# Attention mask added in PSUM, low parts of the rotated queries on GpSimd, second-layer weights loaded later

## The diff under test

The transposed scores get the mask in PSUM from one more matmul a unit, of an identity and a mask of -1e30; GpSimd's masking goes, and TensorE waits for the exps themselves. The low parts of the rotated queries are made by GpSimd, between its sums. The second-layer weights are loaded by SyncE's queue ahead of the fourth tile's rows, and no longer by ScalarE's queue at the start of the stage.

```diff
+                made(g.affine_select(out=causal_t[:, :, :], in_=causal_t[:, :, :], compare_op=ALU.is_ge, fill=-1e30,
+                                     base=0, pattern=[[0, 4], [1, P]], channel_multiplier=-1))
...
-                def mask(b, a):
-                    exps, = counts(pool, UNITS * b.idx + 3 * a + 3)
-                    pool.wait_ge(consts_made, NCONSTS)
-                    wait(pool, exp_done, exps)
-                    for k, tile in enumerate((p0[:, 4 * a:4 * a + 4, 0:P], p1[:, 4 * a:4 * a + 4, :])):
-                        ins = g.affine_select(out=tile, in_=tile, compare_op=ALU.is_ge, fill=fill0, base=0,
-                                              pattern=[[0, 4], [1, P]], channel_multiplier=-1)
-                        ins.then_inc(masked, 1)
+                def q_lo(b, n):
+                    wait(pool, r_hi_made, 4 * b.idx + n + 3)
+                    if n == 0:
+                        wait_parts_free(pool, b)
+                    g.tensor_tensor(parts[:, b.par, 1, 1, 2 * n:2 * n + 2, :],
+                                    rope_sum[:, n].rearrange("p (g t) -> p g t", g=2),
+                                    parts[:, b.par, 1, 0, 2 * n:2 * n + 2, :], ALU.subtract).then_inc(q_lo_made, 1)
...
                     if b := at(3):
                         rstd_kv_of(b)
-                    if b := at(-1):
-                        mask(b, 2)
                     if b := at(-2):
                         rstd1_of(b)
+                    if b := at(2):
+                        q_lo(b, 1)
                     if b := at(3):
                         rope_sum_of(b, 0)
-                    if b := at(-1):
-                        mask(b, 3)
...
-                    if b := at(0):
-                        mask(b, 0)
...
-                    if b := at(0):
-                        mask(b, 1)
+                    if b := at(3):
+                        q_lo(b, 0)
                     if b := at(3):
                         rope_sum_of(b, 3)
...
-                        if s == 11 and (b := at(3)):
-                            q_lo(b, 0)
-                        if s == 2 and (b := at(2)):
-                            q_lo(b, 1)
...
-                            ins = t.matmul(bank[:, k * T:(k + 1) * T], ks[:, h, 0:P], qs[:, h, :], start=True, stop=True)
+                            t.matmul(bank[:, k * T:(k + 1) * T], ks[:, h, 0:P], qs[:, h, :], start=(k == 0), stop=False,
+                                     skip_group_check=True)
+                        ins = t.matmul(bank.rearrange("p (h t) -> p h t", h=2)[:, :, 0:P], identb[:, :],
+                                       causal_t[:, 0:2, :], start=False, stop=True, skip_group_check=True)
...
-                            ins = t.matmul(bank[:, k * P:(k + 1) * P], ks[:, h, P:T], qs[:, h, P:T], start=True, stop=True)
+                            t.matmul(bank[:, k * P:(k + 1) * P], ks[:, h, P:T], qs[:, h, P:T], start=(k == 0), stop=False,
+                                     skip_group_check=True)
+                        ins = t.matmul(bank, identb[:, :], causal_t[:, :, :].rearrange("p a t -> p (a t)"),
+                                       start=False, stop=True, skip_group_check=True)
...
-                    pe.wait_ge(masked, b.idx * 8 + 4 * half + 4)
+                    pe.wait_ge(exp_done, b.idx * UNITS + 6 * half + 6)
...
                 def step(at):
+                    if (b := at(4)) and b.idx == 3:
+                        sp.dma_start(w2_sb[:, :, :, :], w2.rearrange("e (c p) d -> p e c d", p=P)).then_inc(w2_in, 16)
                     if (b := at(4)) and b.idx == 5:
...
-                act.dma_start(w2_sb[:, :, :, :], w2.rearrange("e (c p) d -> p e c d", p=P)).then_inc(w2_in, 16)
                 act.wait_ge(w1_in, 16 * (E // 2))
```

More of the change, by code:

```diff
@@ L31 @@
 NWEIGHTS = 14
-NCONSTS = 20
+NCONSTS = 22
 E = 8
@@ L144, in attention @@
         causal = sb("causal", [P, 4, P], BF16)
+        causal_t = sb("causal_t", [P, 4, P], BF16)
         neghalf = sb("neghalf", [P, 2], F32)
@@ L254, in attention @@
         exp_done = sem("exp_done")
-        masked = sem("masked")
         pv_done = sem("pv_done")
@@ L362, in _ @@
                 made(g.memset(causal[:, :, :], 0.0))
+                made(g.memset(causal_t[:, :, :], 0.0))
                 made(g.memset(v_aug[:, :, :, :, :], 0.0))
@@ L446, in scatter @@
                             in_=x1[:, b.slot, k, r], in_offset=None).then_inc(scattered[b.slot], 16)
-                fill0 = g.to_reg(0.0)
                 def step(at):
@@ L724, in rope @@
                                         table[:, :].unsqueeze(1).broadcast_to([P, 2, T]), ALU.mult).then_inc(done, 1)
[L726 to L730, removed]
                 def norm(b):
```

## What the kernel has to compute

```python
# x: (32, 256, 128); 16 heads, 8 content and 32 rotary dimensions each
q = jnp.concatenate([q_content, q_rope], axis=-1)
k = jnp.concatenate([k_content, k_rope], axis=-1)
scores = jnp.einsum('bhqd,bhkd->bhqk', q, k) * scale
scores = jnp.where(causal[None, None], scores, jnp.float32(-jnp.inf))
attn = jax.nn.softmax(scores, axis=-1)
out = jnp.einsum('bhqk,bhkd->bhqd', attn, v)
...
x = _layernorm(x + attention(x))
# 8 experts, the best two of each token
h = jax.nn.gelu(jnp.einsum('td,ndh->tnh', xt, w1) + b1, approximate=False)
out_all = jnp.einsum('tnh,nhd->tnd', h, w2) + b2
...
x = _layernorm(x + ffn(x))
```

## The kernel as it stood

| | before |
|---|---|
| median of three runs | 1201.45 us |
| profiled execution, its own time | 1206.66 us |
| its span in the trace | 1204.9 us |
| TensorE matmuls busy | 926.0 us (77%) |
| VectorE busy | 859.5 us (71%) |
| ScalarE busy | 697.7 us (58%) |
| GpSimd busy | 863.7 us (72%) |
| mean granted TensorE clock | 0.918 |

### One profiled run, no edit

The page is one execution under the profiler, slowest core; times in us unless marked ns, Lnnn a source line. Parts: engine busy times, 40 slices in busy tenths (PEclk is TensorE's granted clock), DMA queues, the critical chain, the costliest instruction groups (busy, mean ns, idle before and its releaser), DMA issues. The chain is left out here.

```text
span 1204.9 us, 31498 instructions
## 1 busy us (share of the span) xinstructions
PE 926.0 (77%) x9667; PEld 755.3 (63%) x9760; DVE 859.5 (71%) x2010; ACT 697.7 (58%) x1684; POOL 863.7 (72%) x1029
## 2 busy tenths in 40 slices
PE   2689888888787888878888888887039999999500
PEld 2467666666665666656666666565039999999500
DVE  5789899999998999989999999964332111111175
ACT  2356656556555565555565656554057777777376
POOL 5667678887776777868877887755518777778575
PEclk9999889999998999989999999997569999999855
DMA  1656345544553443535434553430383232222365
GB/s 51 146 108 122 80 96 129 121 99 90 117 120 92 114 94 93 124 91 129 99 90 116 124 111 89 102 86 28 126 190 81 80 87 83 82 82 64 100 185 166
DMA packets 141342, 126.13 MB, mean 105 GB/s; under 512 B 13312, under 2 KB 109840, under 8 KB 141168
## 3 DMA queue, kind: packets, MB, share of 16 engines
q1 hardware_dynamic: 129024, 100.74, 36.1%
q0 software_dynamic: 8640, 17.97, 4.8%
q10 hardware_dynamic: 3504, 5.28, 1.6%
HBM read 32.23 MB, written 24.31 MB: 47 GB/s over the span
## 5 line engine op out<-in xcount | busy, mean ns | idle before, releaser
L546 ACT ACTIVATE p<-ps_exp 128x512 f32<-128x512 f32 x384 | 229.9, 601 | 226.8 <-PE ps_exp L996 154.4
L395 POOL TENSOR_TENSOR rope_sum<-rope_cos,rope_sin 128x512 f32<-128x512 f32 x128 | 162.8, 1273 | 68.2 <-DVE rope_sin L722 63.8
L678 DVE TENSOR_REDUCE row_max<-ps_max 128x2 f32<-128x512 f32 x256 | 173.9, 680 | 28.6 <-PE ps_max L975 28.2
L410 POOL TENSOR_SCALAR_AFFINE_SELECT p<-p 128x512 f32<-128x512 f32 x256 | 175.1, 708 | 22.1 <-ACT p L546 21.8
L1295 POOL DMA_INDIRECT y_dram<-ys,xs x142 | 139.0, 979 | 47.3 <-issue 42.2
L1457 DVE TENSOR_TENSOR ys<-ps_y,b_sb 128x256 f32<-128x256 f32 x71 | 30.2, 425 | 196.8 <-PE ps_y L1530 195.7
L444 POOL DMA_INDIRECT xs_dram<-x,row_no x128 | 129.5, 1012 | 32.9 <-issue 31.2
L1530 PE MATMUL ps_y<-w_sb,hid 128*128 x1136 | 138.5, 275 | 1.2 <-ACT hid L1351 1.2
L1530 PEld LDWEIGHTS ps_y<-w_sb,hid 128*128 128x128 f32 x1136 | 132.3, 192 | 2.4 <-issue 1.7
L1351 ACT ACTIVATE hid<-ps_h,b_sb 128x256 f32<-128x256 f32 x284 | 111.6, 475 | 13.5 <-PE ps_h L1519 13.4
L973 PE MATMUL ps_max<-k_stack,q_stack 120*128 120x256 f16 x512 | 102.3, 282 | 17.0 <-issue 7.5
(11 more groups left out here) (188 smaller groups left out, 2324.9 us busy)
## 6 DMA issues: line engine op xcount, KB each, us to landing
k_stack<-parts SPq DMA_DIRECT2D x96, 256.0 KB
q_stack<-parts SPq DMA_DIRECT2D x96, 256.0 KB
xs<-xs_dram SPq DMA_DIRECT2D x71, 132.0 KB, 2.3
y<-y_dram SPq DMA_DIRECT2D x32, 256.0 KB, 3.4
k_stack<-parts SPq DMA_DIRECT2D x96, 64.0 KB
q_stack<-parts SPq DMA_DIRECT2D x96, 64.0 KB
x_in<-x SPq DMA_DIRECT2D x32, 128.0 KB, 5.4
x_res<-x SPq DMA_DIRECT2D x32, 128.0 KB, 5.2
```

The costliest lines, as they stand in the source:

```text
L395: g.tensor_tensor(rope_sum[:, s], rope_cos[:, s], rope_sin[:, s], ALU.add).then_inc(sum_done, 1)
L410: ins = g.affine_select(out=tile, in_=tile, compare_op=ALU.is_ge, fill=fill0, base=0, pattern=[[0, 4], [1, P]], channel_multiplier=-1)
L546: a.activation(dst, ps_exp[:, u % 2], ACT.Exp, scale=SCALE).then_inc(exp_done, 1)
L678: v.tensor_reduce(row_max[:, 1, h:h + 2], ps_max[:, u % 2].rearrange("p (h t) -> p h t", h=2), AX.X, ALU.max).then_inc(max_done, 1)
```

## Expected

VectorE set the pace before; TensorE's need, 22.9 us a batch, would become the larger, with 0.8 of waits making 23.7. Gains of 43 us over 29 batches and 2 from the weights' load gave 1156 us, range 1128 to 1186.

## On the chip

Faster: a run takes 4.5% less time than it did.

The kernel after takes 1148.83 us (median of four runs, 1145.53 to 1149.36) against 1201.53 us before: a ratio of 0.9545 with a 95% interval of 0.9513 to 0.9578. The profiled execution of after spans 1147.1 us, 57.8 us less than that of before, which was itself some 5 us longer than the median of its kernel.

What follows compares the result with a forecast made beforehand.

Steps and rivals of the forecast that it cites:

- VectorE's relief by the two subtractions: Attention stage: moving two 1.119 us subtractions per batch off VectorE was to save it 2.2 us a batch.
- The relief by the masks: Attention stage: VectorE's SBUF operations, stretched while GpSimd works, were to give back 0.5 us a batch.
- TensorE's price: Attention stage: the added mask products were to cost TensorE 1.9 us a batch, raising its need from 21.0 to 22.9.
- estimated waits: Attention stage: TensorE's remaining waits on the order of VectorE's work, put at 0.8 us a batch.
- Batches of 23.7 us: Attention stage: a batch was to take about 23.7 us, gaining 1.5 us over about 29 full batches, 43 us.
- The weights' load: Start of the experts: three tiles' rows ahead of the second-layer weights may bring 2 us, TensorE then waiting for those weights.
- The way to a slower kernel: Attention: added products delay the next maxima on in-order TensorE, VectorE waits; 25.6 us a batch, about 1211 us; slower 0.08.

## Review

### Why the prediction held in its sum and missed in its main term

The prediction said 1156 us within 1128 to 1186, and 1148.8 was measured. That VectorE is relieved and TensorE pays came out, but most of the relief came from another place than it said. That the total lies so near is partly luck: misses of opposite sign met in it. A batch below is the time from one batch's end to the next in the even part of the attention stage.

**The main cause.** GpSimd's masking operations lengthened VectorE's operations on SBUF, and VectorE set the pace. With the mask moved to TensorE alone, and VectorE doing the very same instructions, the kernel took 1153.4 us where it had taken 1201.4, and VectorE's busy time for a batch fell from 24.2 to 21.6 us. With the same masking operations put back on a tile that nobody reads it took 1199.5 us, and VectorE was busy 23.9 us a batch. So neither a wait for the masks' results nor the TensorE clock made the difference (from 400 to 700 us the granted clock was 0.99, almost all at 2.4 GHz, in both of these runs). The timeline of before shows one such place, a comparison of VectorE with both inputs in SBUF (start us, duration, engine, line):

```profile
442.06 1.22 POOL L410 TENSOR_SCALAR_AFFINE_SELECT p<-p 128x512 f32<-128x512 f32 x2
...
443.25 1.15 POOL L401 TENSOR_TENSOR parts<-rope_sum,parts 128x512 f16<-128x512 f32 x1
443.39 2.39 DVE L768 TENSOR_TENSOR above<-score 128x128 f32<-128x128 f32 x1
444.37 1.26 POOL L395 TENSOR_TENSOR rope_sum<-rope_cos,rope_sin 128x512 f32<-128x512 f32 x1
```

and this is the same place with the mask on TensorE alone:

```profile
441.00 1.16 POOL L404 TENSOR_TENSOR parts<-rope_sum,parts 128x512 f16<-128x512 f32 x1 [0.90 <-ACT parts L473]
...
441.91 0.69 DVE L665 TENSOR_REDUCE row_max<-ps_max 128x4 f32<-128x512 f32 x1 [0.32 <-remote]
...
442.12 1.27 POOL L398 TENSOR_TENSOR rope_sum<-rope_cos,rope_sin 128x512 f32<-128x512 f32 x1
...
442.52 1.01 DVE L752 TENSOR_TENSOR above<-score 128x128 f32<-128x128 f32 x1
```

In both, the comparison ends some 0.15 us after GpSimd's last operation: 445.78 after 445.63, 443.53 after 443.39. GpSimd's subtraction and sum run back to back in both. Before, two masks stood ahead of them, the comparison began 0.14 us after the start of the subtraction, and it sat through both. Without the masks the subtraction is over when the comparison begins, and it sits through the sum alone. That gives 1.3 of the 2.5 us. Much of the rest comes from small operations that no longer meet a mask, as the product that finds a token's places (642 ns before, 181 without masks). The row maximum beside the comparison reads PSUM and keeps its 0.69 us while GpSimd works.

How a mask holds VectorE directly is seen on the product that normalises keys and values, with both inputs in SBUF, first beside masks that nobody reads and then beside memsets of the same length in their place:

```profile
448.60 1.31 POOL L417 TENSOR_SCALAR_AFFINE_SELECT idle_tile<-idle_tile 128x512 f32<-128x512 f32 x2
...
449.55 0.44 DVE L707 TENSOR_TENSOR kvn<-qkv,rstd_kv 128x64 f32<-128x64 f32 x1
```

```profile
435.22 1.32 POOL L417 MEMSET idle_tile<- 128x720 bf16 x2
...
436.18 0.21 DVE L704 TENSOR_TENSOR kvn<-qkv,rstd_kv 128x64 f32<-128x64 f32 x1
```

Beside masks it ends 0.08 us after the second one; beside memsets it ends 0.15 us before it. The Trainium skill, on its page "SBUF — State Buffer", section "Who interferes with whom", says that a VectorE instruction with two SBUF inputs contends with a GpSimd instruction that reads SBUF and not with one that only writes it. By that rule masks exchanged for memsets of the same length should free such operations, and the traces agree: this product took 210 ns in the mean with memsets, 413 with masks, and the kernel 1174.3 us against 1199.5. The memsets are not free, though, as the kernel took 1153.4 us with neither: they still delay GpSimd's own subtractions and sums into VectorE's operations, and the comparison took 2.27 us with them. And a VectorE operation with a single input in SBUF waited for them too: the conversion of the row numbers took 603 ns, 386 with masks and 0.17 us where GpSimd left it alone.

**VectorE's relief by the two subtractions, put at 2.2 us a batch: missed.** This is the step that failed. Moved to GpSimd alone, with the masks left there, they made the kernel slower, 1211.1 against 1201.4 us: batches took 24.5 us where they had taken 24.6, and the first one was done 5.9 us later. With the masks gone from GpSimd they are worth 0.4 us a batch, 22.4 against 22.8. Their mean of 1.12 us was in part waiting for GpSimd: of the two in a batch one takes 0.68 us and the other 1.55. And once they are on GpSimd, its next sum and its masks meet other operations of VectorE: the flags that mark a token's two experts began at 441.70 us, 0.1 us into such a sum, and ended with it, at 442.91. They rose from 600 to 1145 ns in the mean, and the two tests behind them, which tell the first expert from the second, from 162 to 659 each.

**The relief by the masks, estimated at 0.5 us a batch: far too low.** It was 2.5 us of VectorE's busy time. The estimate took the stretching of one comparison as a small matter; it was the largest thing the change had to give. Together the two wrong terms gave VectorE about the right need, 21.6 us a batch against 21.2 measured (278.1/300 of 22.9 us). That is luck.

**TensorE's price, put at 1.9 us a batch on top of 21.0: too high.** The time of a batch was summed from this need, 22.9 us, and 0.8 us of estimated waits. With the whole change TensorE was busy 281.1/300 of 22.9 us, 21.4, and idle 1.4. The products themselves were not far off: issued a second time they added 1.4 us to its busy time. So its other work takes some 0.9 us less than before; the granted clock, 0.99 for 0.97, would give 0.4 of that by an estimate (a fiftieth of 20.9 us), and the rest stays open. While VectorE set the pace the products, together with the wait for the masks that they do away with, cost nothing (1199.5 us with them and with GpSimd's masking time, 1203.5 before, on the same chip). Once TensorE was nearly full, issuing them twice cost 0.75 us a batch and 25 us in all.

**Batches of 23.7 us, 29 of them, 43 us.** Measured were 22.9 us in the mean from 400 to 700 us, and 62.3 us over the 31 intervals of the 32 batches, 742.6 us before and 680.4 after. Some 7 us of that may be scatter, since the kernel with only the second-layer weights' load moved, whose attention is that of before, took 735.2. Against it stood something that the prediction left out: the first batch is done 6.7 us later (103.2 against 96.5 us). The runs with the subtractions on GpSimd reach that point at 102.4 to 104.4 us, the others at 94.3 to 99.6, so the later start goes with the subtractions; what in the start delays it stays open.

**The weights' load, 2 us.** In the traces the experts' last result comes 1.6 us earlier in its stage: tiles start 5.7 us earlier, and TensorE then waits 3.9 us for the weights, as the prediction said. With only this load moved the last result comes 3.0 us earlier, and the kernel took 1197.7 us against 1201.4; the ratio's interval, 0.9956 to 1.0025, doesn't tell that from nothing.

**The way to a slower kernel**, that added products hold back the maxima, did not come about: TensorE had the room, 1.4 us a batch.

### What to carry to other kernels

When an engine is busy for nearly all of a stage, as VectorE was here for 96% of it, look first at whether its instructions take longer than the same shape elsewhere. A small VectorE operation on SBUF that takes several times what a larger one on PSUM takes (here 2.34 us against 0.68) may be waiting for GpSimd, and the profile books that as busy. Little of such time is won by moving the instruction to GpSimd, since most of it comes back in the next one that meets GpSimd: here 0.1 to 0.4 of 2.2 us a batch were won. Take work away from GpSimd instead, most of all what reads SBUF, and give it to an engine that has room, here TensorE.

### What the runs showed of the hardware that was not expected

- The waiting moves. A 128x32 operation of VectorE took 168 ns before, 369 with the subtractions alone on GpSimd and 1241 with the whole change, though it is the same instruction; the member flags took 600, 1145 and 1166.
- VectorE mostly did not get in between two operations of GpSimd that followed each other without a gap: the comparison at 443.39 us began during the first and ended after the second, 2.39 us for what took 0.29 in the last steps of attention, when GpSimd ran only scatters. It is not so everywhere: in the first batch of the same trace the comparison began 0.18 us before the end of the same subtraction and took 0.32 us, although the sum followed at once.
- A GpSimd memset of 0.70 us costs this kernel about half of what a masking operation of 0.72 us costs, 21 against 46 us for eight a batch (by the ratios to the kernel before on the same chips, 1.8% against 3.7% of it).
- What waits for GpSimd is not only operations with two inputs in SBUF: the conversion of the row numbers, with one, ended 0.03 us after a memset that it met, 0.61 us for what takes 0.17.
